# Chunk 6's x_b from DRAM, and a new order of loads, copies and splits ahead of the main loop

### What is the reference?

```python
B, M, D = 512, 40, 16; H = 100           # fp32 throughout
curr = base = inputs                     # B x M x D
for Wk, bk in zip([W0, W1, W2], [b0, b1, b2]):
    z = einsum('bid,bjd->bdij', base, curr)
    curr = einsum('bdij,ijh->bhd', z, Wk) + bk[None, :, None]
    logit.append(curr)
out = sum(concatenate(logit, axis=1), axis=-1) @ lin_w + lin_b
```

### What was edited?

Chunk 6's x_b of the first block comes from DRAM, issued after all weight loads, in place of a select on TensorE. W2's four pieces are loaded ahead of W0's second piece. There are 12 warming matmuls in place of 20, then one fp32 matmul on `acc`, and the first piece of V stands ahead of the first two selects. D's group 2 stands ahead of the select of chunk 5 and is copied out of PSUM by VectorE with a semaphore of its own. ScalarE rounds chunk 2 before V, casts W0's second piece after V, and rounds chunk 3 before it copies D's group 3; VectorE splits chunks 2 and 3 sooner. GpSimd's third store of D moves to SyncE's queue, and GpSimd's low part of W0's first piece stands ahead of the sum of the second.

```diff
@@ -18,6 +18,7 @@
 BODY = 2 * C
 PRODUCT_AT = 16
 C1_AT = 2 * C - 1
+SELECTED = 5
 
 VP = 4
 VG = 5
@@ -41,7 +42,7 @@
 RIGHT = P + T - 1 + C - 1 - F
 DW = LEFT + F + RIGHT
 DB = 48
-DS_SP, DS_POOL = 7, 3
+DS_SP, DS_POOL = 8, 2
 WC_CUTS = (0, 1, 3, C)
 WQ_CUTS = (0, 2, C)
 PREP_CUTS = (0, 2, 4, C)
@@ -51,7 +52,7 @@
 
 LOW_AT = 64
 SW = 128 + C - 1
-WARM = 20
+WARM = 12
 E_AT = 0
 Z_AT = E_AT + DR
 ZW = QT + VG
@@ -135,6 +136,7 @@
         const_done = sem("const_done")
         const_copied, select_rounded = sem("const_copied"), sem("select_rounded")
         dgroup_done, dgroup_copied = sem("dgroup_done"), sem("dgroup_copied")
+        dgroup_copied_dve = sem("dgroup_copied_dve")
         wc_sums, wc_highs, wc_ready = sem("wc_sums"), sem("wc_highs"), sem("wc_ready")
         wq_sums, wq_highs, wq_ready = sem("wq_sums"), sem("wq_highs"), sem("wq_ready")
         last_sums, last_highs, last_ready = sem("last_sums"), sem("last_highs"), sem("last_ready")
@@ -193,21 +195,24 @@
             load_xb(0, 0)
             load_w0(0)
             sp.dma_start(small_sb[:, :], small).then_inc(small_loaded, 16)
-            load_w0(1)
             for i in range(VP):
                 load_w2(i)
+            load_w0(1)
             for i in W1_ORDER:
                 load_w1(i)
             load_w0(2)
+            for c in range(SELECTED + 1, C):
+                load_xb(0, c)
             sp.wait_ge(dgroup_copied, 1)
             store_d(sp, 0, LEFT + 4 * GI, 4 * GI, LOWER - 4 * GI, (8, 8 + DB))
             sp.wait_ge(dgroup_copied, 3)
             store_d(sp, 0, LEFT, 0, 2 * GI, (0, DB))
             store_d(sp, 1, LEFT + UPPER_AT[0], 0, 2 * GI, (DR - DB, DR))
-            sp.wait_ge(dgroup_copied, 4)
+            sp.wait_ge(dgroup_copied_dve, 1)
             store_d(sp, 0, LEFT + 2 * GI, 2 * GI, GI, (0, DB))
             store_d(sp, 1, LEFT + UPPER_AT[2], 2 * GI, GI, (DR - DB, DR))
-            sp.wait_ge(dgroup_copied, 5)
+            store_d(sp, 1, 0, 3 * GI - (LEFT - 2 * GI), LEFT - 2 * GI, (0, 32))
+            sp.wait_ge(dgroup_copied, 4)
             store_d(sp, 0, LEFT + 3 * GI, 3 * GI, GI, (4, 4 + DB))
             store_d(sp, 1, LEFT + UPPER_AT[3], 3 * GI, GI, (10, 10 + DB))
             sp.wait_ge(equals_cleared, 1)
@@ -240,11 +245,11 @@
 
                 u, c = divmod(m, C)
                 dve.wait_ge(xa_loaded[u % 2], it * 16 + 16 * (u // 2 + 1))
-                if 0 < m < C:
+                if 0 < m <= SELECTED:
                     dve.wait_ge(selected, m)
                     x_b = sel_ps[m % 2][0:K, :]
                 else:
-                    dve.wait_ge(xb_loaded[c], it * 32 + 16 * (u if c > 0 else u + 1))
+                    dve.wait_ge(xb_loaded[c], it * 32 + 16 * (u + 1 if c == 0 or c > SELECTED else u))
                     x_b = xb_z[0:K, c, :]
                 nc.vector.tensor_tensor(xb_z[0:K, c, :], x_a[0:K, u % 2, :], x_b, ALU.mult).then_inc(z_done, 1)
 
@@ -274,6 +279,11 @@
                 dve.wait_ge(xa_high, 1)
                 nc.vector.tensor_tensor(x_split[LOW_AT:K], x_a[LOW_AT:K, 0, :], x_split[LOW_AT:K].bitcast(fp32),
                                         ALU.subtract).then_inc(xa_split, 1)
+
+            def copy_d(g):
+                dve.wait_ge(dgroup_done, D_ORDER.index(g) + 1)
+                nc.vector.tensor_copy(w2_d[:, g * GI * J:(g + 1) * GI * J], d_ps[D_ORDER.index(g) % 2]
+                                      ).then_inc(dgroup_copied_dve, 1)
 
             def first_weights(i):
 
@@ -302,12 +312,14 @@
             form(0, 1)
             form(0, 2)
             split(0, 1)
+            split(0, 2)
             form(0, 3)
             form(0, 4)
+            copy_d(2)
+            split(0, 3)
             form(0, 5)
-            split(0, 2)
             form(0, 6)
-            for m in range(3, C):
+            for m in range(4, C):
                 split(0, m)
             first_weights(0)
             first_weights(1)
@@ -358,12 +370,12 @@
 
             act.wait_ge(xa_loaded[0], 16)
             nc.scalar.activation(x_split[0:K], x_a[0:K, 0, :], ACT.Copy).then_inc(xa_high, 1)
-            round_high(0, 0)
             act.wait_ge(small_loaded, 16)
             nc.scalar.activation(select_r[:, :], select_sb, ACT.Copy).then_inc(select_rounded, 1)
+            round_high(0, 0)
             cast_w0(0)
-            cast_w0(1)
             round_high(0, 1)
+            round_high(0, 2)
             act.wait_ge(v_multiplied, 1)
             nc.scalar.activation(v_rows[:, :], v_ps, ACT.Copy).then_inc(v_rows_copied, 1)
             act.wait_ge(const_done, 1)
@@ -371,13 +383,12 @@
             nc.scalar.activation(v_sb[:, :], vt_ps, ACT.Copy).then_inc(v_copied, 1)
             nc.scalar.activation(const_sb[:, :], const_ps, ACT.Identity, bias=linb,
                                  scale=float(D)).then_inc(const_copied, 1)
+            cast_w0(1)
             copy_d(4)
             copy_d(0)
             copy_d(1)
-            round_high(0, 2)
-            copy_d(2)
+            round_high(0, 3)
             copy_d(3)
-            round_high(0, 3)
             cast_w0(2)
             for m in range(4, BODY):
                 if m == GATHER_AT:
@@ -423,15 +434,13 @@
                                         chunks(wc_high, c0, c1).bitcast(fp32), ALU.subtract).then_inc(wc_ready, 1)
 
             sum_w0(0)
+            low_w0(0)
             sum_w0(1)
-            low_w0(0)
             low_w0(1)
             pool.wait_ge(dgroup_copied, 3)
             store_d(pool, 0, LEFT + F, 0, RIGHT, (32, DR), d_stored_pool)
             store_d(pool, 1, LEFT - 2 * GI, 0, 2 * GI, (0, 32), d_stored_pool)
             sum_w0(2)
-            pool.wait_ge(dgroup_copied, 4)
-            store_d(pool, 1, 0, 3 * GI - (LEFT - 2 * GI), LEFT - 2 * GI, (0, 32), d_stored_pool)
             low_w0(2)
             pool.wait_ge(wc_ready, len(WC_CUTS) - 1)
             nc.gpsimd.memset(q_sides[0:P, 1, 0:J], 0.0).then_inc(equals_cleared, 1)
@@ -511,6 +520,7 @@
             def v_piece(i):
 
                 if i == 0:
+                    pe.wait_ge(small_loaded, 16)
                     nc.tensor.matmul(v_ps[0:QT, :], lw2_hot, lw2_row, start=True, stop=False)
                 pe.wait_ge(w2_loaded[i], 16)
                 for n in range(2 * i, 2 * i + 2):
@@ -551,9 +561,11 @@
             pe.wait_ge(filled, 1)
             for _ in range(WARM):
                 warm()
+            pe.wait_ge(acc_done, 1)
+            nc.tensor.matmul(warm_ps[0:J, :], acc[:, 0:J], acc[:, 0:B], start=True, stop=True)
+            v_piece(0)
             select_xb(1)
             select_xb(2)
-            v_piece(0)
             v_piece(1)
             c1_chunk(0, 0)
             v_piece(2)
@@ -565,9 +577,8 @@
             d_group(4)
             d_group(0)
             d_group(1)
+            d_group(2)
             select_xb(5)
-            d_group(2)
-            select_xb(6)
             d_group(3)
             for m in range(1, C):
                 c1_chunk(0, m)
```

### What did one profiled run look like?

One profiled execution on the slowest core, in us unless ns is written; L12 is line 12 of the kernel. 1 busy time (PEld: TensorE's weight loads), 2 busy tenths in 40 slices (PEclk: granted clock), 3 DMA queues, 4 the chain that ended last, 5 costly groups with the idle time before them and its releaser, 6 DMA issues.

```text
span 179.9 us, 2520 instructions
## 1 busy us (share of the span) xinstructions
PE 175.2 (97%) x798; PEld 118.7 (66%) x798; DVE 152.1 (85%) x138; ACT 73.7 (41%) x79; POOL 13.0 (7%) x20
## 2 busy tenths in 40 slices
PE   6999989999999999999999999999999999999994
PEld 2374557777777777777777777677777777777760
DVE  0696896399999999999999999999999999993022
ACT  2535750064642464236432644264426442530021
POOL 3631624000000000000000000000000000000000
PEclk9999999999999999999999999999999999999999
DMA  5998834999978587857795778477957740000000
GB/s 188 381 413 317 231 87 120 417 416 410 281 229 296 163 236 227 319 141 230 229 327 143 233 226 315 149 231 225 283 182 233 226 133 0 0 4 0 0 0 0
DMA packets 12038, 37.06 MB, mean 206 GB/s; under 512 B 2481, under 2 KB 3325, under 8 KB 12030
## 3 DMA queue, kind: packets, MB, share of 16 engines
q1 hardware_dynamic: 11066, 36.36, 61.4%
q10 hardware_dynamic: 868, 0.32, 0.8%
q0 software_dynamic: 96, 0.27, 0.6%
HBM read 35.88 MB, written 1.07 MB: 205 GB/s over the span
## 4 chain that ended last, share of the span: by engine, by line
PE 95%; POOL 1%; issue 1%; DVE 1%; ACT 1%; ACTq 0%; DVEq 0%; POOLq 0%
PE c_ps L456 42%; PE q_ps L456 42%; PE q_ps L509 4%; PE q_ps L544 2%; PE c_ps L500 1%; PE q_ps L500 1%; POOL wc_low L422 1%; PE q_ps L520 1%; PE q_ps L465 1%; PE q_ps L547 1%; PE c_ps L594 1%; PE c_ps L597 0%; DVE acc L326 0%; DVE w_post L270 0%; ACT out_sb L404 0%
## 5 line engine op out<-in xcount | busy, mean ns | idle before, releaser
L337 ACT ACTIVATE z_high<-xb_z 126x1024 fp32r<-126x1024 f32 x56 | 59.2, 1061 | 79.3 <-DVE xb_z L249 79.1
L256 DVE TENSOR_TENSOR z_low<-xb_z,z_high 126x1024 fp32r<-126x1024 f32 x56 | 68.9, 1233 | 0.9 <-ACT z_high L337 0.8
L249 DVE TENSOR_TENSOR xb_z<-x_a,xb_z 126x1024 f32<-126x1024 f32 x50 | 61.0, 1220 | 9.4 <-DMA xb_z<-xw 9.3
L456 PE MATMUL c_ps<-z_high,wc_high 126*101 126x512 f32 x112 | 35.4, 396 | 0.7 <-POOL wc_low L422 0.7
L456 PE MATMUL c_ps<-z_low,wc_high 126*101 126x512 f32 x112 | 35.0, 394 | 0.0
L456 PE MATMUL c_ps<-z_high,wc_low 126*101 126x512 f32 x112 | 35.0, 394 | 0.0
L456 PE MATMUL q_ps<-z_high,wq_high 126*101 126x512 f32 x108 | 33.9, 395 | 0.0
L456 PE MATMUL q_ps<-z_high,wq_low 126*101 126x512 f32 x108 | 33.8, 394 | 0.0
L456 PE MATMUL q_ps<-z_low,wq_high 126*101 126x512 f32 x108 | 33.7, 393 | 0.0
L456 PEld LDWEIGHTS c_ps<-z_high,wc_high 126*101 126x101 f32 x112 | 18.3, 165 | 9.1 <-POOL wc_low L422 1.2
L456 PEld LDWEIGHTS c_ps<-z_high,wc_low 126*101 126x101 f32 x112 | 18.5, 165 | 7.5
(11 more groups left out here) (56 smaller groups left out, 60.6 us busy)
## 6 DMA issues: line engine op xcount, KB each, us to landing
xb_z<-xw SPq DMA_DIRECT2D x50, 512.0 KB, 4.3
x_a<-xa SPq DMA_DIRECT2D x8, 512.0 KB, 4.9
w_post<-w1x SPq DMA_DIRECT2D x4, 512.0 KB, 8.6
w_d<-w2h SPq DMA_DIRECT2D x4, 404.0 KB, 6.1
pair_sb<-w_pairs SPq DMA_DIRECT2D x1, 404.0 KB, 11.6
d_dram<-w_d SPq DMA_DIRECT2D x2, 189.4 KB, 2.8
d_dram<-w_d SPq DMA_DIRECT2D x4, 94.7 KB, 2.6
pair_sb<-d_dram ACTq DMA_DIRECT2D x3, 82.9 KB
```

The costliest lines, as they stand in the source:

```text
L249: nc.vector.tensor_tensor(xb_z[0:K, c, :], x_a[0:K, u % 2, :], x_b, ALU.mult).then_inc(z_done, 1)
L256: nc.vector.tensor_tensor(z_low[0:K, m % SLOTS, :], xb_z[0:K, c, :], z_high[0:K, m % SLOTS, :].bitcast(fp32), ALU.subtract).then_inc(low_d ...
L337: nc.scalar.activation(z_high[0:K, m % SLOTS, :], xb_z[0:K, m % C, :], ACT.Copy).then_inc(high_done, 1)
L456: last = nc.tensor.matmul(ps[0:J, h * B:(h + 1) * B], w[0:K, c * J:(c + 1) * J], z[0:K, slot, h * B:(h + 1) * B], start=(c == 0 and k == 0 ...
```

### How fast was the old version?

| | |
|---|---|
| time, median of 3 (lowest, highest) | 181.58 us (181.56, 182.77) |
| the profiled execution's own time | 181.67 us |
| its span | 179.9 us |
| TensorE busy | 175.2 us, 97% |
| VectorE busy | 152.1 us, 85% |
| ScalarE busy | 73.7 us, 41% |
| GpSimd busy | 13.0 us, 7% |
| TensorE's share of the chain that ended last | 95% |
| granted TensorE clock, all 40 slices | 9 tenths or more |

### What happened to the run time?

The edit hardly moved the run time (-0.42%).

| | before | after |
|---|---|---|
| time, median | 181.57 us (16 runs, 181.41 to 182.77) | 180.81 us (16 runs, 180.48 to 181.06) |
| ratio, 95% interval | | 0.9958 (0.9951 to 0.9966) |
| profiled execution's own time | 181.67 us | 180.75 us |
| span | 179.9 us | 179.0 us |
| TensorE busy | 175.2 us | 173.0 us |

The kernel is 0.76 us faster, and the spans differ by 0.9 us. The q products begin 0.91 us sooner, and from there on TensorE shows no gap until its tail in either kernel, so all that was gained lies ahead of them.

The account below looks back on a forecast made before the run. TensorE was taken to bound the kernel, idling 0.74 us for the low part of W0's last piece. Chunk 3 about 1.0 us sooner, limited by the q products' first weights, gave a 0.8 us gain: 180.8 us, range 180.1 to 181.9 us.

Parts of the forecast that it names:

- main sum: Low part of W0's last piece: 20.45 + 0.53 + 1.56 gives 22.6 us, so chunk 3 on TensorE begins about 1.0 us sooner.
- the cast alone: ScalarE's cast of W0's last piece, started at 21.36 us behind other jobs, should start when the sum ends, 20.45 us.
- The end of the low part: GpSimd's low part of W0's last piece, awaited by chunk 3, should end at 22.6 us in place of 23.55.
- The select that leaves TensorE: Chunk 6's select, about 0.66 us of its 0.73 us row, leaves TensorE; alone that would only lengthen its idle time.
- The strongest way to end slower: Chunk 6's load delays D's stores by 1.2 us or more; weights come at about 29.8 us, TensorE waits: 182.2 us.
- The first weights of the q products: Ready at 28.75 us before, through D's last stores and a GpSimd clear; both 0.5 to 0.9 us sooner, less the load's share.
- the 0.2 us that the forecast took off: Allowance at the start of the q products for their first weights: gain put at 0.8 us, with chunk 3 about 1.0 sooner.
- The front: TensorE's start: fewer warming matmuls and an earlier V shift only work that waits for W1's last piece anyway.

### Why was the prediction right?

The forecast was 180.8 us; 180.81 us was measured, well inside the range. The time came out nearly to the digit, but two errors in its main sum cancel, and one needed step was not in it.

**The main cause.** TensorE waited 0.74 us for the low part of W0's last piece in front of chunk 3, and ScalarE's order made that low part late. ScalarE stood idle for 1.07 us until TensorE had D's group 3, with the rounding of chunk 3 queued behind that copy, although chunk 3's product had been ready since 15.2 us. In the kernel before, exchanging only ScalarE's rounding of chunk 3 and its copy of D's group 3 gave 180.81 us, a ratio of 0.9956 (0.9944 to 0.9969), against 0.9958 (0.9951 to 0.9966) for the whole change. All else in the change together adds nothing that these runs can measure.

The forecast took the gain to come through the cast alone. The exchange moved the cast from 21.36 to 20.57 us, but through the rounding also VectorE's split of chunk 3, from 21.50 to 20.76 us, and the low part ended 0.82 us after that split without the exchange and 0.85 us after it with it. An early cast alone is not enough: with chunk 6's x_b by DMA as the only edit to the kernel before, the cast started at 20.50 us and the low part ended at 22.34 us, but the split started only at 21.43 us, chunk 3 at 23.57 us in place of 23.60, and the time was 181.68 us. As an estimate, 0.58 us of the 0.74 us was the low part held up beside the split (1.56 us, less the 0.98 us that it took where VectorE read one operand from PSUM).

In the changed kernel the cast no longer depends on that order: with the rounding of chunk 3 behind the copy of D's group 3 again, and VectorE's split of chunk 3 behind chunk 6's product again, the cast still started at 20.42 us, when GpSimd's sum of the piece ended at 20.38 us. D's group 3 came 0.56 us sooner there than before (18.25 and 18.81 us), where the forecast had about 0.7 us.

**The end of the low part: 22.6 us forecast, 22.63 us measured, by other terms.** That is luck. The forecast started the cast when GpSimd's sum of the piece ends, at 20.45 us, and added 0.53 us for the cast and 1.56 us for the low part; these add up to 22.54 us, which it gave as 22.6. The sum of the piece ended 0.27 us sooner, at 20.18 us (19.29 + 0.89), because it took 0.89 us in place of 1.22: before, it ran beside a VectorE split that reads SBUF twice, now beside a product that reads x_b from PSUM. The cast took 0.54 us, and the low part took 1.80 us, 0.24 us more than forecast. Taking 1.56 us as the instruction's cost was the mistake; beside a VectorE product that reads x_b from PSUM, in the changed kernel with chunk 6's x_b selected again, it takes 0.98 us. The rest is a wait for VectorE: in the seven kernels (before, changed and five of the experiments) whose VectorE ran an instruction with both inputs in SBUF when the low part began, it ended 0.81 to 0.85 us after that instruction, whatever its own start. In the changed kernel that was chunk 6's product, which ends at 21.79 us; before, the split of chunk 3, which ended at 22.73 us, ahead of 23.55. The Trainium skill has this as a rule, in "SBUF — State Buffer", section "Who interferes with whom": a VectorE instruction with two SBUF inputs contends with a GpSimd instruction that reads SBUF, and the order of issue decides which of them waits. The trace agrees, in both directions: the split that started while the low part was running took 1.97 us against 1.21 to 1.23 us of the undisturbed ones.

**The select that leaves TensorE, forecast to lengthen only the idle time.** Right as to the time, incomplete as to the mechanism. With chunk 6's x_b by DMA as the only edit to the kernel before, the time was 181.68 us (ratio 1.0008, 0.9998 to 1.0017) and the wait at chunk 3 grew from 0.74 to 1.63 us. But it had become a wait for VectorE's split of chunk 3, held up behind chunk 6's product, which waited for the load until 20.28 us; beside the low part the split then took 2.00 us. The prediction never named VectorE's order. It was needed: with only that order undone in the changed kernel the time was 181.65 us (ratio 1.000, 0.9986 to 1.0015), the gain gone.

**The strongest way to end slower: the new load holds up the stores of D.** It did not, and the real danger lay elsewhere. SyncE's queue waited 2.0 us for the stores both before and after, the gathers began at 23.34 us and not 23.81, and with the load as the only edit they began at 23.07 us. Where the load can cost time is VectorE, whose product of chunk 6 waits for it, and the split of chunk 3 with it unless that split stands ahead.

**The first weights of the q products, forecast 0.5 to 0.9 us sooner.** They came 0.84 us sooner, at 27.91 us, and TensorE needed them at 28.32 us, so the 0.2 us that the forecast took off for them was not taken. Chunk 3 came 0.91 us sooner in place of 1.0. In spans the gain is 0.9 us, in medians 0.76 us.

**The front, forecast to be worth nothing.** With 20 warming matmuls and none on `acc`, the old order of loads and the old place of V's first piece the changed kernel took 180.91 us (ratio 0.9962, 0.9948 to 0.9975), not told apart from 180.81 us. TensorE then begins D 0.5 us later, but the last group of D starts at 18.2 us either way: in the changed kernel after a wait of 0.49 us for W1's last piece, and with the old front without a wait.

**What stays open.** Whether the DMA of chunk 6's x_b is worth anything once VectorE's order is right is below what was resolved: 180.97 us with the select against 180.81 us, with intervals that overlap. In the changed kernel ScalarE's order was never undone alone, and in no run was the split of chunk 3 moved sooner without the cast. GpSimd's third store moved to SyncE's queue, and VectorE's copy of D's group 2, were not tried alone.

### What carries over to other kernels?

Where the bottleneck engine has one short wait left, follow the chain behind it through each engine's queue, and look for a job that was ready sooner than it was started: one exchange of two instructions was worth as much here as a rewrite of the whole prologue. An exchange can act through more than the wait that one looks at: here it moved a job of VectorE too. Taking work off the bottleneck engine ahead of such a wait bought nothing here, and the operand that now comes later can put a new wait in front of the same instruction. Before an instruction's duration goes into a sum, look at what its neighbour did in that time, since part of it may be a wait.

### What did the runs show of the hardware?

GpSimd's low part of W0's last piece (126 x 404) is shown as busy for 0.98 to 1.81 us. Its end is set by VectorE: 23.55 us after a split ending at 22.73, 22.83 us after one ending at 21.98, 22.63, 22.34 and 22.81 us after products from SBUF that end at 21.79, 21.51 and 22.00 us. Beside a product with x_b in PSUM it took 0.98 us. GpSimd's sum of the same piece behaves alike: 0.89 us beside such a product and also with VectorE idle, and 1.22, 1.29 and 1.51 us beside a split, 0.75 to 0.76 us behind which it ends. The profile shows the blocked time as busy time, not as idle time.

The DMA engines can be nearly idle with a load still outstanding. In the kernel before, they were 18% busy between 17 and 18 us, by the table of stretches, while W0's last piece, issued at 7.55 us, let GpSimd go on only at 19.23 us:

```profile
16.00:17.00 1.00, 1.00 (x6) 0.30 (x2) 0.34 (x1) 0.75 (x2) 0.00 (x0) 1.00 0.84 322
17.00:18.00 1.00, 1.00 (x5) 0.20 (x4) 0.67 (x1) 1.00 (x2) 0.49 (x1) 1.00 0.18 51
```

The last two columns are the DMA share and GB/s; ahead of them stand the busy shares of the engines with their counts, and TensorE's granted clock. With 512 KB more behind it in the changed kernel the same piece landed at the same time, 19.2 us. Over the eight profiled executions the sum that needs it began between 18.8 and 19.7 us, so one pair of profiles can't show a small effect. Why it lands so late was not tried.
